# A residual graph layer on one core: rows moved between ScalarE, VectorE and GpSimd in its dense stage

## The chip, the core and the metric

One core of a Trainium2 chip runs the whole kernel. The metric is the device time of one execution, in microseconds (us). Five engines run side by side, each through its own queue in program order: TensorE (PE in the profile; its weight loads are PEld), VectorE (DVE), ScalarE (ACT), GpSimd (POOL) and SyncE (SP, which here only issues transfers). They meet through semaphores: an instruction waits until a counter has reached a value, and raises another when it has ended.

## The reference

100,000 nodes have 48 features each (`x`); 25,000 edges carry a message from `dst` to `src`. The part that this change touches comes after the edges:

```python
agg = segment_sum(msg, src)            # N x 48
tot = segment_sum(mj, src)             # N
agg = agg / clip(tot, 1e-08)[:, None]
x1  = h + agg
x1  = (x1 - mean(x1)) / sqrt(var(x1) + 1e-5) * gamma + beta     # over the 48 features
out = layernorm(h + x1)                                          # the same, without gamma and beta
```

## The kernel before

**Edge stage, up to about 647 us.** Messages are computed in chunks of 512 edges and added row by row into `sums`, a table in device memory of 49 columns (48 of `agg`, one of `tot`). The nodes' own rows meanwhile come into `xc`, centred. The change doesn't touch this stage.

**Dense stage, from there to the end.** The nodes are cut into 46 tiles (`NST`). A tile is 128 partitions by 17 rows (`CJ`) of 48 features, so one whole operation on a tile has 816 elements per partition. A tile passes through the engines over six turns. The function `turns` calls a body `turn_t(n, f, on)` of each engine for turn f = 0 to 51: the first ten turns are written out, 36 run as three rounds of a loop of 12, six are written out at the end. `on(lag)` is true where tile f - lag exists, so in one turn every engine works on several tiles of different age. The steps of one turn f, in each engine's own order:

- **SP** fetches tiles of `sums` into a ring of four (`fetch`) and stores finished tiles (`store`), which waits for both `s_o` and `s_op`.
- **VectorE**: in even turns the clamp and the reciprocal of `tot` for two tiles at once (L778, L782); the sum over features of tile f-4 (`vsum`, L789); the sums of squares `ss` (L798: of tile f-2's first norm and tile f-5's second in one instruction); `agg` times the reciprocal for tile f (L805); the reciprocal `rs` of both deviations (L815); gamma on the rows of tile f-3 from `GA` on (L821); the last scaling of tile f-5 on the rows from `OC` on (L827).
- **GpSimd**: the addition of `xc` to tile f-1 (L462); gamma on the first `GA` rows of tile f-3 (L466); `rs` times tile f-2 (L471), which waits for L815 of this turn.
- **TensorE**: for tile f-4, in a ring of three PSUM buffers (`ZRING`), it adds beta (L940) and `xc` (L941), then tile f-4 itself (L946, waits for gamma) and minus its mean (L951, waits for `vsum`). This is z, which both ScalarE and VectorE read. L940 waits until tile f-7 has been scaled out of the same buffer (`s_o`, `s_op`).
- **ScalarE**: the last scaling of tile f-6, one instruction of 48 elements for each row (L567, function `scaled`); the square root of both sums (L582, waits for L798 of this turn); the squares of tile f-1 (L588, waits for L462); the squares of z of tile f-4 (L593, two instructions, waits for L951).

ScalarE scales 12 of the 17 rows of a tile, eight before the square root and four behind it (`OA, OC = 8, 12`), VectorE the other five. Before its rows of a tile ScalarE waits until VectorE has done its own on that tile (`s_op`).

Of the kernel before, what the change touches and what calls it, by code (L numbers as in the profile page):

```python
# [5 lines left out]
ALU = mybir.AluOpType  # L6
# [6 lines left out]
P = 128  # L13
# [62 lines left out]
SET_TOTAL = 45  # L76
TRAIL = 9
FIRST = 13
OA, OC = 8, 12
GA = 12  # L80
ZRING = 3
UNROLL = 12
SPLIT = ((0, CA), (CA, CJ))
# [3 lines left out]
def gnn_resnorm(nc, x, table, src_row, dst_col, src_col, weight, attr, z_rows, z_before, w1, b1, w2, emb_t, adapt_t,  # L87
# [3 lines left out]
    with ctx:  # L91
# [184 lines left out]
        def row_z(q, a, b):  # L276

            n = int(a >= CA)
            return p_z[q][:, n, (a - n * CA) * H:(b - n * CA) * H].rearrange("p (j k) -> p j k", k=H)

        def turns(eng, body):

# [195 lines left out]
        def _(act):  # L478
# [84 lines left out]
            def scaled(f, h, a, b):  # L563

                q = f % TRING
                for j in range(a, b):
                    last = nc.scalar.activation(z_t[q][:, j, :], row_z(f % ZRING, j, j + 1)[:, 0, :], ACT.Copy,  # L567
                                                scale=rs[h][:, CJ + j, :])
                return last

            def turn_t(n, f, on):
                if on(6):
                    act.wait_ge(s_rs, n - 2)
                    act.wait_ge(s_out[(f - 6) % TRING], nth(n - 6, f - 6, TRING, 16))
                    act.wait_ge(s_op, n - 5)
                    scaled(f - 6, (f - 1) % 2, 0, OA)
                if on(2) or on(5):
                    a, b = 0 if on(2) else CJ, 2 * CJ if on(5) else CJ
                    act.wait_ge(s_ss, n - 1)
                    if f >= 3:  # L580
                        act.wait_ge(s_rs, n - 2)
                    nc.scalar.activation(sd[:, a:b, :], ss[:, a:b, :], ACT.Sqrt, scale=1.0 / H, bias=eps[:, :]).then_inc(s_sd, 1)  # L582
                if on(6):
                    scaled(f - 6, (f - 1) % 2, OA, OC).then_inc(s_o, 1)
                if on(1):
                    k, q = n - 1, (f - 1) % TRING
                    act.wait_ge(s_y, k + 1)
                    nc.scalar.activation(sq[:, 0:CJ, :], y_t[q], ACT.Square).then_inc(s_q1, 1)  # L588
                if on(4):
                    k, q = n - 4, (f - 4) % TRING  # L590
                    act.wait_ge(s_z, k + 1)
                    for a, b in SPLIT:
                        last = nc.scalar.activation(sq[:, CJ + a:CJ + b, :], row_z((f - 4) % ZRING, a, b), ACT.Square)  # L593
                    last.then_inc(s_q2, 1)

            turns(act, turn_t)


        @block.vector
        def _(dve):  # L600
# [164 lines left out]
                                   xc[:, lo:XJ, :], ALU.mult, ALU.add).then_inc(s_xd, 1)  # L765


            dve.wait_ge(s_agg[0], 32)
            V.tensor_copy(p_gam, gam[:, :, :]).then_inc(s_gam, 1)

            def turn_t(n, f, on):
                if on(0) and f % 2 == 0:
                    r, h = f % TRING, f // 2 % 2
                    for i in range(2):
                        dve.wait_ge(s_agg[r + i], nth(n, f, TRING, 32))
                    if f >= 2:
                        dve.wait_ge(s_rt, n)
                    V.tensor_scalar(p_rm, agg_all[:, r * CJ:(r + 2) * CJ, H:S], TOT_MIN, None, ALU.max).then_inc(s_rm, 2)  # L778
                    dve.wait_ge(s_rm, n + 2)
                    if f >= 4:  # L780
                        dve.wait_ge(s_t, n - 2)
                    V.reciprocal(p_rt[h], p_rm).then_inc(s_rt, 2)  # L782
                if on(4):
                    k, q, h = n - 4, (f - 4) % TRING, (f - 4) % 2
                    dve.wait_ge(s_v, k + 1)
# [13 lines left out]
                if on(0):  # L799
                    q, h, i = f % TRING, f // 2 % 2, f % 2  # L800
                    dve.wait_ge(s_rt, n + 1)
                    if f >= TRING:
                        dve.wait_ge(s_vs, n - (TRING - 1))
                        dve.wait_ge(s_pv, n - (TRING - 1))
                    V.tensor_tensor(y_t[q], agg_t[q][:, :, 0:H],  # L805
                                    p_rt[h][:, i * CJ:(i + 1) * CJ, :].broadcast_to([P, CJ, H]), ALU.mult).then_inc(s_t, 1)
                if on(2) or on(5):
                    a, b = 0 if on(2) else CJ, 2 * CJ if on(5) else CJ
                    dve.wait_ge(s_sd, n - 1)
                    if f >= 4 and f - 4 < NST:  # L810
                        dve.wait_ge(s_u, n - 3)
                    if f >= 7:
                        dve.wait_ge(s_o, n - 6)
                        dve.wait_ge(s_op, n - 6)
                    V.reciprocal(rs[f % 2][:, a:b, :], sd[:, a:b, :]).then_inc(s_rs, 1)  # L815
# [7 lines left out]
                if on(5):  # L823
                    k, q = n - 5, (f - 5) % TRING
                    dve.wait_ge(s_rs, n - 1)
                    dve.wait_ge(s_out[q], nth(k, f - 5, TRING, 16))
                    V.tensor_tensor(z_t[q][:, OC:CJ, :], row_z((f - 5) % ZRING, OC, CJ),  # L827
                                    rs[f % 2][:, CJ + OC:2 * CJ, :].broadcast_to([P, CJ - OC, H]), ALU.mult).then_inc(s_op, 1)

            turns(dve, turn_t)  # L830

# [182 lines left out]
```

## Time and profile before

| | |
|---|---|
| median of 3 runs | 898.4 us (898.3 to 900.92) |
| the profiled execution | 901.18 us, its span 899.3 us |
| busy in the span: TensorE | 648.1 us (72%) |
| VectorE | 614.2 us (68%) |
| ScalarE | 473.2 us (53%) |
| GpSimd | 734.5 us (82%) |
| busy in 680 to 860 us: TensorE, VectorE, ScalarE, GpSimd | 169.8, 173.5, 153.1, 174.8 of 180 us |
| granted TensorE clock in 680 to 860 us | 1.00 of 2.4 GHz |

The shares over the whole span mix two stages. The last line but one is for the steady part of the dense stage alone, where three engines are busy for over 94% of the time. There the engines' queues overlap two instructions in a row a little (a mean duration is longer than the distance from one start to the next), so distances between starts are used below, not sums of durations. The profiled execution is 2.8 us above the median.

### The profile page before, as it was taken

The numbers are of one execution on the slowest core, as the hardware profiler recorded it, in microseconds if no ns is written. First come the engines' busy times: TensorE is split into PE (matmuls) and PEld (weight loads), VectorE is DVE, ScalarE is ACT, GpSimd is POOL, SyncE is SP. The second block draws the span as 40 slices with busy tenths as digits, with TensorE's granted clock in tenths as the row PEclk, the third lists the DMA queues.
The fourth block names the chain that finished last, engine by engine and source line by source line (L and its number), as shares of the span: only waits on it lengthen the run. The fifth ranks groups of instructions, "written<-read, shape, count | busy, mean of one in ns | idle before, by whom it ended". The sixth has DMA issues, their size and how long they took to land.

```text
span 899.3 us, 13477 instructions
## 1 busy us (share of the span) xinstructions
PE 648.1 (72%) x3490; PEld 507.0 (56%) x3490; DVE 614.2 (68%) x2083; ACT 473.2 (53%) x1332; POOL 734.5 (82%) x551
## 2 busy tenths in 40 slices
PE   0667767767777768667784875787149999999996
PEld 0557657656676757556674765677024444444443
DVE  5565866666666667666563654567069999999994
ACT  0536544444444444444452533342028888888887
POOL 7777888888888888888888878785589999999992
PEclk9877876676666676776656555566559999999999
DMA  7996444444444444444444343422344454545422
GB/s 246 419 398 165 87 84 86 84 85 84 64 81 76 84 85 84 84 85 85 76 67 74 58 76 50 101 17 12 57 123 157 165 178 161 186 155 184 166 96 111
DMA packets 76097, 106.47 MB, mean 118 GB/s; under 512 B 36979, under 2 KB 55939, under 8 KB 74243
## 3 DMA queue, kind: packets, MB, share of 16 engines
q1 hardware_dynamic: 40416, 94.75, 31.5%
q0 software_dynamic: 34496, 9.96, 15.3%
q10 hardware_dynamic: 1122, 1.04, 0.4%
q8 instruction: 26, 0.43, 0.2%
q14 instruction: 37, 0.30, 0.1%
HBM read 61.92 MB, written 43.79 MB: 118 GB/s over the span
## 4 chain that ended last, share of the span: by engine, by line
POOL 40%; issue 19%; DMA 16%; DVE 9%; ACT 9%; PE 4%; SPq 2%; ACTq 1%; DVEq 0%; POOLq 0%
POOL sums L444 29%; DMA sums<-arena 11%; POOL arena L430 9%; DVE ss L798 8%; DMA sums<-xc 4%; ACT arena L567 4%; ACT arena L588 2%; ACT arena L593 2%; SPq L323 2%; PE ps L946 1%; PE ps L951 1%; PE ps L941 1%; DMA bet<-in_beta 1%; DMA arena<-sums 1%; POOL arena L462 0%
## 5 line engine op out<-in xcount | busy, mean ns | idle before, releaser
L444 POOL DMA_INDIRECT sums<-arena x196 | 311.3, 1588 | 70.8 <-issue 58.4
L430 POOL DMA_INDIRECT arena<-in_table,arena x196 | 197.2, 1006 | 59.6 <-issue 52.3
L892 PE MATMUL ps<-arena 128*128 128x196 bf16 x784 | 129.8, 355 | 97.8 <-ACT arena L502 97.3
L905 PEld LDWEIGHTS ps<-arena 128*128 128x128 f32 x980 | 172.6, 267 | 11.9 <-DVE arena L752 3.3
L892 PEld LDWEIGHTS ps<-arena 128*128 128x128 bf16 x784 | 108.4, 143 | 111.9 <-ACT arena L502 104.4
L905 PE MATMUL ps<-arena 128*128 128x49 f32 x980 | 166.0, 343 | 3.1 <-DVE arena L752 3.1
L502 ACT ACTIVATE arena<-arena 128x512 bf16<-128x512 int32 x196 | 129.7, 711 | 24.1 <-DMA arena<-in_attr 12.6
L567 ACT ACTIVATE arena<-ps,rs 128x48 f32<-128x48 f32 x552 | 116.2, 339 | 0.1
L509 ACT ACTIVATE arena<-ps,arena 128x512 bf16<-128x512 f32 x49 | 33.6, 686 | 154.9 <-PE ps L850 154.9
L698 DVE SCALAR_TENSOR_TENSOR arena<-arena 128x128 f32<-128x128 int32 x196 | 100.1, 548 | 0.0
L681 DVE SCALAR_TENSOR_TENSOR ps<-arena,ps 128x196 f32<-128x196 f32 x196 | 75.1, 424 | 35.0 <-PE ps L892 35.0
L462 POOL TENSOR_TENSOR arena<-arena,xc 128x816 f32<-128x816 f32 x46 | 88.1, 1915 | 9.7 <-DVE arena L805 9.7
L946 PE MATMUL ps<-arena,identf 128*128 128x480 f32 (+1 forms) x184 | 72.0, 515 | 32.3 <-POOL arena L466 32.3
L798 DVE TENSOR_REDUCE ss<-arena 128x34 f32<-128x1632 f32 (+1 forms) x49 | 85.4, 1742 | 7.8 <-ACT arena L593 4.1
L538 ACT ACTIVATE arena<-ps 128x196 f32<-128x196 f32 x49 | 16.4, 335 | 139.9 <-DMA sums<-arena 124.6
L941 PE MATMUL ps<-xc,identf 128*128 (+2 forms) x184 | 80.9, 526 | 0.0
L471 POOL TENSOR_TENSOR arena<-arena,rs 128x816 f32<-128x816 f32 x46 | 71.6, 1557 | 8.4 <-DVE rs L815 8.1
L951 PE MATMUL ps<-vsum,mean_w 128*128 128x480 f32 (+1 forms) x184 | 71.8, 513 | 0.0
L946 PEld LDWEIGHTS ps<-arena,identf 128*128 128x128 f32 x184 | 35.2, 192 | 61.8 <-issue 53.3
L529 ACT ACTIVATE arena<-ps,arena 128x48 f32<-128x48 f32 x196 | 59.9, 384 | 18.9 <-issue 12.6
L741 DVE TENSOR_TENSOR arena<-arena 128x4 int32<-128x4 f32 x49 | 8.1, 164 | 88.5 <-DMA sums<-arena 88.5
L850 PE MATMUL ps<-arena 128*128 128x128 bf16 x196 | 28.6, 296 | 52.6 <-DVE arena L674 52.4
(107 smaller groups left out, 1094.2 us busy)
## 6 DMA issues: line engine op xcount, KB each, us to landing
sums<-xc SPq DMA_DIRECT2D x14, 1372.0 KB, 22.8
out<-arena SPq DMA_DIRECT2D x45, 408.0 KB, 2.6
xc<-in_x SPq DMA_DIRECT2D x44, 408.0 KB, 4.5
arena<-in_src_row SPq DMA_DIRECT2D x49, 256.0 KB, 3.2
arena<-sums SPq DMA_DIRECT2D x45, 220.5 KB, 2.9
arena<-sums SPq DMA_DIRECT2D x45, 196.0 KB, 2.8
arena<-in_attr SPq DMA_DIRECT2D x49, 80.0 KB, 3.9
arena<-in_table,arena POOLq DMA_INDIRECT x196, 4.2
```

The lines of the kernel that those rows point to most:

```text
L430: pool.indirect_dma_start(tg[r][:, t, :], None, table, bass.IndirectOffsetOnAxis(ap=cols[:, g:g + 1], axis=0)).then_inc(s_tg[r], 16)
L444: pool.indirect_dma_start(sums, bass.IndirectOffsetOnAxis(ap=idx[r][:, t:t + 1], axis=0), agg[q][:, t, :], None, compute_op=ALU.add).then_ ...
L462: nc.gpsimd.tensor_tensor(y_t[q], y_t[q], xc[:, bass.ds(k * CJ, CJ), :], ALU.add).then_inc(s_y, 1)
L502: last = nc.scalar.activation(above[f % 2][:, k, :], row[f % RING], ACT.Sign, bias=edge[:, k:k + 1])
L567: last = nc.scalar.activation(z_t[q][:, j, :], row_z(f % ZRING, j, j + 1)[:, 0, :], ACT.Copy, scale=rs[h][:, CJ + j, :])
L698: last = V.scalar_tensor_tensor(mask[q][:, o:o + (t + 1) * P], row[r][:, 0:(t + 1) * P], srcf[:, bass.ds(c * C + t, 1)], tri[:, (C - 1 - t ...
L798: V.reduce_sum(ss[:, a:b, :], sq[:, a:b, :], axis=AX_X).then_inc(s_ss, 1)
L892: last = mm(p_look[g][:, b * ZW:(b + 1) * ZW], above[f % 2][:, k, t * P:(t + 1) * P], zdiff[:, k, :], start=(k == 0), stop=(k == ZK - 1))
L905: last = mm(p_agg[:, k * S:(k + 1) * S], mk[:, o:o + P], rhs[:, t, :], start=(t == k), stop=(t == C - 1))
L941: mm(row_z(w, a, b), identf[:, :], xc[:, bass.ds(k * CJ + a, b - a), :], start=False, stop=False)
L946: last = mm(row_z(w, a, b), identf[:, :], y_t[q][:, a:b, :], start=False, stop=False)
L951: last = mm(row_z(w, a, b), mean_w[:, :], vsum[h][:, a:b, :].broadcast_to([P, b - a, H]), start=False, stop=True)
```

## The change

Five edits, all in the dense stage:

1. ScalarE scales 14 rows of a tile (`OC = 14`) in one run ahead of the square root; `OA` is gone. VectorE scales the other three. The semaphore `s_o` rises at the end of that run.
2. ScalarE squares z (tile f-4) ahead of the squares of tile f-1; before it was the other way round.
3. Gamma: GpSimd takes 11 rows (`GA = 11`), VectorE six.
4. Tiles 0 and 1 have their clamp and reciprocal of `tot` singly; the copy of gamma into PSUM comes behind the first products of both, not ahead of everything.
5. Of the last two tiles ScalarE scales 8 and 3 rows (`OC_END`), VectorE 9 and 14, split at row 10 where the PSUM bank changes.

```diff
-OA, OC = 8, 12
-GA = 12
+OC = 14
+OC_END = (8, 3)
+GA = 11
...
+        def outs(f):
+
+            return OC_END[f - NST] if f >= NST - 2 else OC
...
                     act.wait_ge(s_op, n - 5)
-                    scaled(f - 6, (f - 1) % 2, 0, OA)
+                    scaled(f - 6, (f - 1) % 2, 0, outs(f - 6)).then_inc(s_o, 1)
...
-                if on(6):
-                    scaled(f - 6, (f - 1) % 2, OA, OC).then_inc(s_o, 1)
-                if on(1):
-                    k, q = n - 1, (f - 1) % TRING
-                    act.wait_ge(s_y, k + 1)
-                    nc.scalar.activation(sq[:, 0:CJ, :], y_t[q], ACT.Square).then_inc(s_q1, 1)
                 if on(4):
...
                     last.then_inc(s_q2, 1)
+                if on(1):
+                    k, q = n - 1, (f - 1) % TRING
+                    act.wait_ge(s_y, k + 1)
+                    nc.scalar.activation(sq[:, 0:CJ, :], y_t[q], ACT.Square).then_inc(s_q1, 1)
...
-            dve.wait_ge(s_agg[0], 32)
-            V.tensor_copy(p_gam, gam[:, :, :]).then_inc(s_gam, 1)
...
-                if on(0) and f % 2 == 0:
-                    r, h = f % TRING, f // 2 % 2
-                    for i in range(2):
+                if on(0) and (f < 2 or f % 2 == 0):
+                    a, b = (f, f + 1) if f < 2 else (0, 2)
+                    r, h = (f - f % 2) % TRING, f // 2 % 2
+                    for i in range(a, b):
                         dve.wait_ge(s_agg[r + i], nth(n, f, TRING, 32))
...
+                    if f == 1:
+                        V.tensor_copy(p_gam, gam[:, :, :]).then_inc(s_gam, 1)
...
-                    V.tensor_tensor(z_t[q][:, OC:CJ, :], row_z((f - 5) % ZRING, OC, CJ),
-                                    rs[f % 2][:, CJ + OC:2 * CJ, :].broadcast_to([P, CJ - OC, H]), ALU.mult).then_inc(s_op, 1)
+                    o = outs(f - 5)
+                    for a, b in SPLIT:
+                        a = max(a, o)
+                        if a < b:
+                            last = V.tensor_tensor(z_t[q][:, a:b, :], row_z((f - 5) % ZRING, a, b),
+                                                   rs[f % 2][:, CJ + a:CJ + b, :].broadcast_to([P, b - a, H]), ALU.mult)
+                    last.then_inc(s_op, 1)
```

ScalarE in the steady part, two turns before (L567 scaling, L582 square root, L588 squares of tile f-1, L593 squares of z):

```order
L567 ACTIVATE arena<-ps1,rs1 128x48 x8
L582 ACTIVATE sd<-ss,eps 128x34
L567 ACTIVATE arena<-ps1,rs1 128x48 x4
L588 ACTIVATE arena<-arena 128x816
L593 ACTIVATE arena<-ps0 128x480
L593 ACTIVATE arena<-ps0 128x336
L567 ACTIVATE arena<-ps2,rs0 128x48 x8
L582 ACTIVATE sd<-ss,eps 128x34
L567 ACTIVATE arena<-ps2,rs0 128x48 x4
```

and in the change (there L572 scaling, L587 square root, L592 squares of z, L597 squares of tile f-1):

```order
L572 ACTIVATE arena<-ps1,rs1 128x48 x14
L587 ACTIVATE sd<-ss,eps 128x34
L592 ACTIVATE arena<-ps0 128x480
L592 ACTIVATE arena<-ps0 128x336
L597 ACTIVATE arena<-arena 128x816
L572 ACTIVATE arena<-ps2,rs0 128x48 x14
L587 ACTIVATE sd<-ss,eps 128x34
```

Nothing stands between the square root and the squares now, and all scaling stands between the squares and the next square root.

VectorE at the start of the dense stage before, from the copy of gamma on:

```order
L769 COPY ps3<-gam 128x48
L778 TENSOR_SCALAR ps3<-arena 128x34
L782 RECIPROCAL ps3<-ps3 128x34
L805 TENSOR_TENSOR arena<-arena,ps3 128x816 x2
L778 TENSOR_SCALAR ps3<-arena 128x34
```

and in the change (L779 clamp, L784 reciprocal, L807 product, L810 copy of gamma):

```order
L779 TENSOR_SCALAR ps3<-arena 128x17
L784 RECIPROCAL ps3<-ps3 128x17
L807 TENSOR_TENSOR arena<-arena,ps3 128x816
L779 TENSOR_SCALAR ps3<-arena 128x17
L784 RECIPROCAL ps3<-ps3 128x17
L807 TENSOR_TENSOR arena<-arena,ps3 128x816
L810 COPY ps3<-gam 128x48
L779 TENSOR_SCALAR ps3<-arena 128x34
```

The product of tile 0 has only tile 0's own clamp and reciprocal ahead of it.

VectorE's last instructions before (`ps0` is the PSUM buffer of the last tile):

```order
L798 TENSOR_REDUCE ss<-arena 128x17
L815 RECIPROCAL rs1<-sd 128x17
L827 TENSOR_TENSOR arena<-ps2,rs1 128x240
L798 TENSOR_REDUCE ss<-arena 128x17
L815 RECIPROCAL rs0<-sd 128x17
L827 TENSOR_TENSOR arena<-ps0,rs0 128x240
```

and in the change:

```order
L800 TENSOR_REDUCE ss<-arena 128x17
L819 RECIPROCAL rs1<-sd 128x17
L835 TENSOR_TENSOR arena<-ps2,rs1 128x96
L835 TENSOR_TENSOR arena<-ps2,rs1 128x336
L800 TENSOR_REDUCE ss<-arena 128x17
L819 RECIPROCAL rs0<-sd 128x17
L835 TENSOR_TENSOR arena<-ps0,rs0 128x336 x2
```

The last scaling on VectorE has grown from 5 rows to 9 and 14, each in two instructions.

## Rows read from the trace of the kernel before

**Rows 1.** Stretches: length, busy us of PE, PEld, DVE, ACT, POOL; granted clock; DMA.
```profile
680.00:860.00 180.00, 169.80 (x512) 85.92 (x513) 173.54 (x257) 153.07 (x586) 174.76 (x110) 1.00 0.51 172
```

**Rows 2.** Timeline of VectorE, turns 25 to 27: start, length, line, tile.
```profile
770.66 1.85 DVE L798 TENSOR_REDUCE ss<-arena 128x34 f32<-128x1632 f32 x1
772.62 1.00 DVE L805 TENSOR_TENSOR arena<-arena,ps 128x816 f32<-128x816 f32 x1
773.54 0.36 DVE L815 RECIPROCAL rs<-sd 128x34 f32<-128x34 f32 x1
...
774.07 0.39 DVE L827 TENSOR_TENSOR arena<-ps,rs 128x240 f32<-128x240 f32 x1
...
774.97 0.95 DVE L789 TENSOR_REDUCE vsum<-arena 128x17 f32<-128x816 f32 x1
775.83 1.84 DVE L798 TENSOR_REDUCE ss<-arena 128x34 f32<-128x1632 f32 x1
777.59 0.99 DVE L805 TENSOR_TENSOR arena<-arena,ps 128x816 f32<-128x816 f32 x1
...
779.35 0.99 DVE L789 TENSOR_REDUCE vsum<-arena 128x17 f32<-128x816 f32 x1
780.45 1.85 DVE L798 TENSOR_REDUCE ss<-arena 128x34 f32<-128x1632 f32 x1
```

**Rows 3.** Timeline of ScalarE over turn 26; idle time before an instruction in brackets.
```profile
777.71 0.33 ACT L582 ACTIVATE sd<-ss,eps 128x34 f32<-128x34 f32 x1 [0.97 <-DVE ss L798]
777.93 0.85 ACT L567 ACTIVATE arena<-ps,rs 128x48 f32<-128x48 f32 x4
778.67 0.90 ACT L588 ACTIVATE arena<-arena 128x816 f32<-128x816 f32 x1
779.44 0.92 ACT L593 ACTIVATE arena<-ps 128x480 f32<-128x480 f32 x2
780.22 1.67 ACT L567 ACTIVATE arena<-ps,rs 128x48 f32<-128x48 f32 x8
```

**Rows 4.** Timeline of VectorE, the sums of squares of turns 6 and 44.
```profile
677.05 1.84 DVE L798 TENSOR_REDUCE ss<-arena 128x34 f32<-128x1632 f32 x1
...
864.37 1.84 DVE L798 TENSOR_REDUCE ss<-arena 128x34 f32<-128x1632 f32 x1
```

**Rows 5.** Timeline of TensorE: first block of turns 27, 47, 48.
```profile
778.93 0.36 PE L940 MATMUL ps<-bet_k,ones 65*128 65x480 bf16 x1 [0.48 <-ACT arena L567]
...
876.73 0.36 PE L940 MATMUL ps<-bet_k,ones 65*128 65x480 bf16 x1
...
881.35 0.36 PE L940 MATMUL ps<-bet_k,ones 65*128 65x480 bf16 x1
```

**Rows 6.** Groups of instructions, 680 to 860 us: busy, mean ns of one.
```profile
L462 POOL TENSOR_TENSOR arena<-arena,xc 128x816 f32<-128x816 f32 x37 | 70.9, 1916 | 0.0
...
L466 POOL TENSOR_TENSOR arena<-arena,gam 128x576 f32<-128x576 f32 x36 | 50.6, 1405 | 0.0
```

**Rows 7.** Timeline of VectorE at the start of the dense stage.
```profile
650.24 0.21 DVE L769 COPY ps<-gam 128x48 f32<-128x48 f32 x1 [21.80 <-DMA arena<-sums]
653.26 0.22 DVE L778 TENSOR_SCALAR ps<-arena 128x34 f32<-128x34 f32 x1 [2.81 <-DMA arena<-sums]
```

**Rows 8.** Timeline of GpSimd at the start of the dense stage.
```profile
655.09 3.77 POOL L462 TENSOR_TENSOR arena<-arena,xc 128x816 f32<-128x816 f32 x2 [9.67 <-DVE arena L805]
660.11 1.56 POOL L471 TENSOR_TENSOR arena<-arena,rs 128x816 f32<-128x816 f32 x1 [1.25 <-DVE rs L815]
...
664.85 1.56 POOL L471 TENSOR_TENSOR arena<-arena,rs 128x816 f32<-128x816 f32 x1
```

**Rows 9.** Timeline of TensorE at the start of the dense stage.
```profile
665.03 3.06 PE L946 MATMUL ps<-arena,identf 128*128 128x480 f32 x4 [32.28 <-POOL arena L466]
```

**Rows 10.** Timeline of ScalarE at the end of the span.
```profile
892.94 3.43 ACT L567 ACTIVATE arena<-ps,rs 128x48 f32<-128x48 f32 x16
```

**Rows 11.** Timeline of VectorE at the end of the span.
```profile
893.44 0.41 DVE L827 TENSOR_TENSOR arena<-ps,rs 128x240 f32<-128x240 f32 x1
```

More of the change, by code:

```diff
@@ L777, in turn_t @@
                         dve.wait_ge(s_rt, n)
-                    V.tensor_scalar(p_rm, agg_all[:, r * CJ:(r + 2) * CJ, H:S], TOT_MIN, None, ALU.max).then_inc(s_rm, 2)
-                    dve.wait_ge(s_rm, n + 2)
+                    V.tensor_scalar(p_rm[:, a * CJ:b * CJ, :], agg_all[:, (r + a) * CJ:(r + b) * CJ, H:S], TOT_MIN, None,
+                                    ALU.max).then_inc(s_rm, b - a)
+                    dve.wait_ge(s_rm, n + (b - a))
                     if f >= 4:
                         dve.wait_ge(s_t, n - 2)
-                    V.reciprocal(p_rt[h], p_rm).then_inc(s_rt, 2)
+                    V.reciprocal(p_rt[h][:, a * CJ:b * CJ, :], p_rm[:, a * CJ:b * CJ, :]).then_inc(s_rt, b - a)
                 if on(4):
```

## The prediction

> **What bounds the kernel now.** I read the page first for the stage: all five edits lie behind about 647 us, in the dense stage. Then the table by stretches for its steady part [rows 1]: of 180 us TensorE is busy for 169.8, VectorE for 173.5, GpSimd for 174.8, ScalarE for 153.1. Three engines have little to give and ScalarE has 27 us, so the question is which waits hold the other three. For that I read the timelines of the engines beside each other over one pair of turns, odd then even, since VectorE has the clamp and reciprocal of `tot` only in even turns.
>
> The pair from `ss` of turn 25 to `ss` of turn 27 takes 780.45 - 770.66 = 9.79 us [rows 2]. It is 5.17 from odd to even and 4.62 from even to odd. What limits each half:
>
> - Even to odd is ScalarE's chain [rows 3]. Its square root follows `ss` of turn 26 at 777.71 (after 0.97 of idleness), then four scaled rows (0.74 to the next start), the squares of tile f-1 (0.77), those of z (0.78); the next eight rows start at 780.22, and `ss` of turn 27, which waited for the squares, at 780.45. So the four rows behind the square root lie on this path, while ScalarE idled ahead of it.
> - Odd to even is VectorE's own work. It has two waits in the pair: 0.20 ahead of L805 in the odd turn (1.96 from `ss` to L805 at 770.66, 1.76 at 775.83), and 0.24 ahead of `ss` (1.10 from L789 to L798 at 779.35, 0.86 at 774.97). Without them its pair is 9.79 - 0.44 = 9.35 us.
> - TensorE's block for a tile is 881.35 - 876.73 = 4.62 us where nothing holds it [rows 5], 9.24 for a pair. In the steady part it also waits, 0.48 ahead of L940 for ScalarE's rows (the four behind the square root: 777.93 + 0.85 = 778.78, start of L940 778.93, so 0.15 from one to the other).
> - GpSimd, where it never waits, has 664.85 - 660.11 = 4.74 us a turn [rows 8], 9.48 a pair.
>
> So four engines have floors of 9.35, 9.48, 9.24 and less for a period of 9.79, and the excess comes from ScalarE's order. From `ss` of turn 6 to that of turn 44 [rows 4] there are 864.37 - 677.05 = 187.3 us: 19 pairs of 9.79 are 186.0, and 1.3 belong to the starts of the loop's three rounds.
>
> **The change, part by part.**
>
> *14 rows in one run, and z squared first.* A run of four rows takes 0.85 us and one of eight 1.67 [rows 3], so a further row costs (1.67 - 0.85) / 4 = 0.205. Fourteen take about 1.67 + 6 x 0.205 = 2.90 us; the next instruction starts 0.11 before the end of a run (0.85 against 0.74), so 2.79 in the queue. ScalarE's turn becomes 2.79 + 0.22 (square root) + 0.77 + 0.78 = 4.56, 9.12 a pair: it gets the least slack it can have below TensorE's 9.24, but is not the bound. What it gains is the place: the rows now run while VectorE sums. From the end of the squares, `ss` is over after 1.94 (0.09 + 1.85), the rows after 2.9 less the overlap, so the square root comes about 0.8 us later than `ss` allows. Of that, VectorE hides most: it has L805 between `ss` and `rs`, 0.92 to the next start, so that `rs` came 2.88 after the start of `ss` before (773.54 - 770.66 [rows 2]). Now the square root starts about 2.6 to 2.7 after the end of the squares, ends 0.33 later, and `rs` follows at about 2.95 to 3.05: a wait of 0.1 to 0.2 in place of the 0.20 that VectorE now has ahead of L805. That wait for L946 goes, because `s_o` now rises before the square root and TensorE's block starts earlier. The wait of 0.24 ahead of `ss` in the even half goes too: the four rows, 0.74, are gone from behind the square root.
>
> Two things can be late next. The squares of z, now first, wait for L951, with the squares of tile f-1 and the next 14 rows queued behind them. The loop is: rows 2.90, 0.15 to L940, block 4.62, about 0.04 to the squares, both squares 1.55, rows again. That is 9.26 for two turns, just the level of TensorE's own 9.24, so TensorE and ScalarE can run locked at about 4.63 a turn. And GpSimd waits for `rs` before L471, with the addition L462 and gamma L466 behind it; it is the next item that has to shrink.
>
> *Gamma: one row from GpSimd to VectorE.* L462 and L466 differ by 240 elements and 1.916 - 1.405 = 0.511 us [rows 6], 2.13 ns an element, so 48 elements are 0.10 us. Of other kinds of tiles it could be 1.405 / 12 = 0.12 or, were the time fixed, 0. I take 0.10: GpSimd's pair is 9.48 - 0.20 = 9.28. VectorE pays: L805 with 816 elements takes 1.00 and L827 with 240 takes 0.39 [rows 2], 1.06 ns an element, 0.05 a row. The sixth gamma row adds 0.05, the two output rows given away save 0.10. VectorE's pair is 9.35 - 0.10 = 9.25.
>
> *The steady period.* Floors are now 9.24 (TensorE), 9.25 (VectorE), 9.28 (GpSimd), 9.12 (ScalarE), loop 9.26. Four engines at one level don't run without any wait; the one that I can place is that of `rs` for the later square root in the odd turn, 0.1 to 0.2. I take 9.28 + 0.17 = 9.45. That is 0.34 less than 9.79, over 19 pairs **6.5 us**. The ends: at the floor of 9.25 it is 10.3 us; at 9.79, if the waits only change place, 0. Below nothing it goes only under the rivals.
>
> *First two tiles singly.* Tile 0 had landed at 650.24, when the copy of gamma that waits for it ran; tile 1 only at 653.26 [rows 7]. Tile 0's product can start at 650.24 + about 0.6 (clamp and reciprocal) = 650.9 and end at 651.9, so GpSimd adds tile 0 to 653.8 and not from 655.09 on [rows 8]. This is not all won. Tile 1 still comes at 653.26: its product ends at 654.9, GpSimd adds it to 656.8 and is then free, where before its L462 pair lasted to 655.09 + 3.77 = 658.86. `rs` of tile 0: squares to 654.7, but VectorE is with tile 1, the copy of gamma and the reciprocals of tiles 2 and 3 until 655.6; sum 1.0, square root 0.35, then L805 of tile 2 is in front of it to 657.5, `rs` to 657.75. L471 starts at 657.8 instead of 660.11: **2.3 us**. From here the fill follows as before, 0.10 shorter by the gamma row, and longer by the new order of squares: in turn 4 the squares of tile f-1 were done while z was awaited; now they come behind z, 0.8 later, on the way to the next `ss`. VectorE, itself waiting then for L946 (which gates L805), hides about half. Net **2.0 us**; the ends are 1.2 and 2.4.
>
> *Last two tiles.* The end is a chain: `rs` of the last tile, then VectorE's five rows 893.44 to 893.85 [rows 11], then ScalarE, which waits for them, with 12 rows. The 16 of the row [rows 10] are four of the tile before and these 12; they end at 892.94 + 3.43 = 896.37, 2.52 after VectorE's. Now VectorE does 14 rows in two instructions: 0.39 + 2 x 0.05 = 0.50 for seven rows each, together 0.95, to 894.40; ScalarE starts 0.12 later and does three rows, 0.85 - 0.2 = 0.65, to 895.2. That saves **1.2 us**. The eight rows of the tile before still stand ahead of the square root as they did, and its other rows on VectorE (nine, about 0.7) end long before `ss` of turn 50. TensorE runs without a gap in the last turns, 4.62 a block, before and now.
>
> **Sum.** 6.5 + 2.0 + 1.2 = 9.7 us. Of the profiled execution, 901.2, this makes 891.5; the median before is 898.4, and 898.4 - 9.7 = **888.7 us**.
>
> **Rivals.**
>
> *The waits change place.* The body gains nothing or little: `rs` waits for the square root in every turn, GpSimd behind it, and the pair stays between 9.65 and 9.79. For it: the square root does come 0.8 later after `ss`, and L471 waited already for `rs` (1.25 in [rows 8]). Against it: what VectorE does in between covers all but 0.2. It gives 0 to 2.7 from the body and 3.2 from the ends, 892.5 to 895.2, say 894.
>
> *ScalarE becomes the bound.* If a row in a long run costs more than 0.205, its turn grows by 14 times the excess. At 0.23 a row the turn is 4.9, the pair 9.8, the body's gain is gone and the time is about 895; at 0.25 the turn is 5.1, and 19 pairs of 10.3 cost 9 us, less 3.2. Against it speaks the run at the end: 12 of the 16 rows from 893.97 (0.12 behind VectorE's end) to 896.37 are 2.40, so eight more than a run of four cost (2.40 - 0.85) / 8 = 0.19 each. The Trainium skill, "ScalarE: Activation LUTs", section "What ACT_TABLE_LOAD costs", prices an activation with one pointer operand at 186 + 93 ns and 0.833 ns an element, with about 93 ns overlapped by the next: 0.226 us for 48 elements, 3.16 for 14. By that ScalarE's turn would be 4.93, its pair 9.87, and the time some 897. The trace is below that price, 0.19 to 0.205, and the sum goes by the trace.
>
> *Slower: TensorE at its lower clock.* In the steady part the granted clock is 1.00, 2.4 GHz. Where TensorE began, after 32 us of idleness, four matmuls of L946 took 3.06 us alone [rows 9], two thirds of the 4.62 that the whole block of fourteen takes at full clock. At 1.2 GHz a block takes 9.2, and each one costs 4.5 us, as no engine then covers it. Three such blocks turn 9.7 into a loss of over 3. TensorE gets denser here, not sparser, and the last turns before, without a gap, kept the clock; so this is unlikely.
>
> *The change doesn't do what it says*: ScalarE's queue as compiled is in the new order, so I give it nothing.
>
> **Chances.** Forecast (885 to 892) 0.70; the waits change place (892 to 895.5) 0.17; ScalarE the bound or other losses in the body that eat the ends too (within 895.5 to 901) 0.08; slower by the clock or by a row of 0.25 us and more 0.05. About 0.3%, 2.7 us, is what a measurement of this kernel can tell from no change: faster is then below 895.7, 0.87; the same 0.08; slower 0.05. The range that holds 8 of 10 takes in the floor of the body (10.3 + 3.2 gives 884.9) and most of the second case: 884.9 to 894.0.
>
> **What would show it.** In the profile after: pairs of `ss` at 9.45 us and not 9.79; ScalarE's idle time ahead of the square root gone and its busy share in the steady part near 95%; some idle time on VectorE ahead of `rs`, released by the square root, of 0.1 to 0.2 a turn; runs of 14 rows of 2.8 to 2.9 us; GpSimd's gamma at about 1.30; the squares of z released by L951. GpSimd's first L462 near 651.9 and its first L471 near 657.8, if the edge stage ends at the same time. At the end VectorE's two instructions of about 0.5, then three rows. Pairs of 9.7 or more, or a ScalarE without any idle time in them, make the forecast wrong.

## The result and the profile after

| | before | changed |
|---|---|---|
| median beside the prediction | 898.3 us (5 runs, 897.94 to 900.92) | 883.15 us (5 runs, 882.12 to 886.16) |
| ratio, 95% interval | | 0.9834 [0.9815, 0.9853] |
| the profiled execution, its span | 901.18, 899.3 | 886.16, 884.3 |

The kernel is faster by 15.1 us where 9.7 were forecast, and the time lies below the range (884.9 to 894.0). In two more sets of runs the changed kernel came to 885.92 and 887.13, by ratios of 0.9859 [0.9836, 0.9883] and 0.9866 [0.9842, 0.9891]; the three gains, 15.1, 13.1 and 11.3, have a mean of 13.2.

The stretch table of the steady part after; the columns are those of [rows 1], here 170 us:

```profile
680.00:850.00 170.00, 166.76 (x508) 83.76 (x508) 166.87 (x255) 163.55 (x652) 168.30 (x109) 1.00 0.53 177
```

All four engines are above 96%: TensorE 98%, VectorE 98%, ScalarE 96% (85% before), GpSimd 99%, and the clock stayed at 2.4 GHz. VectorE's timeline over a pair of turns, odd then even, against [rows 2]:

```profile
762.56 1.84 DVE L800 TENSOR_REDUCE ss<-arena 128x34 f32<-128x1632 f32 x1
764.32 1.00 DVE L807 TENSOR_TENSOR arena<-arena,ps 128x816 f32<-128x816 f32 x1
765.23 0.36 DVE L819 RECIPROCAL rs<-sd 128x34 f32<-128x34 f32 x1
...
767.48 1.84 DVE L800 TENSOR_REDUCE ss<-arena 128x34 f32<-128x1632 f32 x1
769.24 0.99 DVE L807 TENSOR_TENSOR arena<-arena,ps 128x816 f32<-128x816 f32 x1
770.15 0.36 DVE L819 RECIPROCAL rs<-sd 128x34 f32<-128x34 f32 x1
...
771.86 1.84 DVE L800 TENSOR_REDUCE ss<-arena 128x34 f32<-128x1632 f32 x1
```

The pair is 771.86 - 762.56 = 9.30 us, before 9.79. From `ss` to L807 it is 1.76 in both turns: the 0.20 for TensorE is gone. From L807 to `rs` it is 0.91 in both, as short as L807 allows: the wait for the square root that the forecast put there doesn't occur. ScalarE in the same turns, against [rows 3]:

```profile
761.85 2.79 ACT L572 ACTIVATE arena<-ps,rs 128x48 f32<-128x48 f32 x14
764.44 0.41 ACT L587 ACTIVATE sd<-ss,eps 128x34 f32<-128x34 f32 x1
764.67 0.98 ACT L592 ACTIVATE arena<-ps 128x480 f32<-128x480 f32 x2
765.45 0.97 ACT L597 ACTIVATE arena<-arena 128x816 f32<-128x816 f32 x1
766.22 2.88 ACT L572 ACTIVATE arena<-ps,rs 128x48 f32<-128x48 f32 x14
769.35 0.33 ACT L587 ACTIVATE sd<-ss,eps 128x34 f32<-128x34 f32 x1 [0.26 <-DVE ss L800]
```

The first turn shown has no idle time and takes 766.22 - 761.85 = 4.37; the 14 rows take 2.79, and 2.59 to the next start. Once a pair the square root still waits 0.26 for `ss`: VectorE is the later of the two. GpSimd runs back to back at 4.65:

```profile
761.30 1.56 POOL L476 TENSOR_TENSOR arena<-arena,rs 128x816 f32<-128x816 f32 x1
...
765.95 1.56 POOL L476 TENSOR_TENSOR arena<-arena,rs 128x816 f32<-128x816 f32 x1
```

`ss` of turns 6 and 44, against [rows 4]:

```profile
673.21 1.83 DVE L800 TENSOR_REDUCE ss<-arena 128x34 f32<-128x1632 f32 x1
...
851.80 1.84 DVE L800 TENSOR_REDUCE ss<-arena 128x34 f32<-128x1632 f32 x1
```

That is 178.6 us in place of 187.3. The last four blocks of TensorE:

```profile
858.39 0.36 PE L949 MATMUL ps<-bet_k,ones 65*128 65x480 bf16 x1
...
862.85 0.37 PE L949 MATMUL ps<-bet_k,ones 65*128 65x480 bf16 x1
...
867.55 0.36 PE L949 MATMUL ps<-bet_k,ones 65*128 65x480 bf16 x1
...
872.01 0.37 PE L949 MATMUL ps<-bet_k,ones 65*128 65x480 bf16 x1
```

Two of the three distances are 4.46, shorter than the 4.62 that [rows 5] seemed to show as TensorE's own. The trace of the kernel before has such a distance too, right behind [rows 5], from the block at 881.35 to the next:

```profile
885.82 0.37 PE L940 MATMUL ps<-bet_k,ones 65*128 65x480 bf16 x1
```

That is 4.47.

At the start of the dense stage, against [rows 7] and [rows 8], VectorE:

```profile
649.22 0.19 DVE L779 TENSOR_SCALAR ps<-arena 128x17 f32<-128x17 f32 x1 [21.41 <-DMA arena<-sums]
...
651.50 0.19 DVE L779 TENSOR_SCALAR ps<-arena 128x17 f32<-128x17 f32 x1 [0.74 <-DMA arena<-sums]
...
653.92 0.22 DVE L779 TENSOR_SCALAR ps<-arena 128x34 f32<-128x34 f32 x1 [0.76 <-DMA arena<-sums]
```

GpSimd there:

```profile
650.84 1.90 POOL L467 TENSOR_TENSOR arena<-arena,xc 128x816 f32<-128x816 f32 x1 [6.42 <-DVE arena L807]
...
656.63 1.56 POOL L476 TENSOR_TENSOR arena<-arena,rs 128x816 f32<-128x816 f32 x1 [1.61 <-DVE rs L819]
```

Tile 0 is taken as soon as it lands. In the third row VectorE waits 0.76 again, for tiles 2 and 3. At the end, against [rows 10] and [rows 11], VectorE:

```profile
879.64 0.92 DVE L835 TENSOR_TENSOR arena<-ps,rs 128x336 f32<-128x336 f32 x2
```

ScalarE, behind it:

```profile
880.67 0.68 ACT L572 ACTIVATE arena<-ps,rs 128x48 f32<-128x48 f32 x3 [1.37 <-DVE arena L835]
```

ScalarE ends at 881.35, 2.95 before the end of the span (before 2.93).

**Where the 15.0 us between the two spans are.** Tile 0 landed 1.0 us sooner (649.22, before 650.24): the edge stage, which is the same code. From that landing to `ss` of turn 6 it takes 23.99 us, before 26.81: 2.8. From there to turn 44, 8.7. From turn 44 to the end, 32.5 against 34.9: 2.4.

### The profile page after: what moved, and what is told of

The parts are those of the page before. It is cut to its first block and busy times, and to the rows that moved or that the text cites. A ratio compares the mean times of both kernels' runs of the same rounds, so it can differ in the third digit from the quotient of the medians.

```text
span 884.3 us, 13554 instructions
## 1 busy us (share of the span) xinstructions
PE 642.6 (73%) x3490; PEld 502.4 (57%) x3490; DVE 609.5 (69%) x2087; ACT 485.2 (55%) x1407; POOL 730.1 (83%) x551
## 5 line engine op out<-in xcount | busy, mean ns | idle before, releaser
L914 PEld LDWEIGHTS ps<-arena 128*128 128x128 f32 x980 | 170.3, 264 | 12.2 <-DVE arena L755 3.5
L914 PE MATMUL ps<-arena 128*128 128x49 f32 x980 | 163.7, 340 | 3.4 <-DVE arena L755 3.4
L572 ACT ACTIVATE arena<-ps,rs 128x48 f32<-128x48 f32 x627 | 126.1, 376 | 1.6 <-DVE arena L835 1.6
```

The costliest lines, as they stand in the source:

```text
L914: last = mm(p_agg[:, k * S:(k + 1) * S], mk[:, o:o + P], rhs[:, t, :], start=(t == k), stop=(t == C - 1))
```

## The experiments

Four kernels ran beside each other and beside the kernel before, three times. The kernel before came to 897.33 us in the first group, 898.97 in the second and 898.40 in the third. Each profiled execution is compared by the same three distances: landing of tile 0 to `ss` of turn 6 (fill), turn 6 to 44 (body), turn 44 to the end of the span (end).

### First group: what moved the body

**b_onerun**: the kernel before with ScalarE's rows in one run, nothing else.

```diff
-                    scaled(f - 6, (f - 1) % 2, 0, OA)
+                    scaled(f - 6, (f - 1) % 2, 0, OC).then_inc(s_o, 1)
...
-                if on(6):
-                    scaled(f - 6, (f - 1) % 2, OA, OC).then_inc(s_o, 1)
```

> The kernel before with one edit: ScalarE's 12 rows in one run ahead of the square root, s_o raised at its end; nothing behind the square root. Theory A (in the kernel before, the four rows behind the square root held both the squares and TensorE's next block, even in the last turns, so TensorE's own block is shorter than 4.62 us): the pair of turns falls from 9.79 to about 9.48, GpSimd's 2 x 4.74; in turns 45 to 49 the distance between blocks falls from 4.62 to about 4.46; time 898.3 - 19 x 0.31 - 1.2 = 891.2. Theory B (the prediction's step: 4.62 is TensorE's own block): the same pair, but blocks stay at 4.62 in the last turns and the time is about 892.4.

892.16 us, ratio 0.9926 [0.9900, 0.9951]. The body is 180.7, so 6.6 of the 8.7 us come from the place of the rows alone. Pairs are 9.39 at the start of a round of the loop and up to 9.52 at its end. GpSimd has no idle time at all in the body, and the body is its 38 turns of 4.75 or 4.76. GpSimd in the last turns:

```profile
863.71 1.55 POOL L471 TENSOR_TENSOR arena<-arena,rs 128x816 f32<-128x816 f32 x1
...
868.45 1.55 POOL L471 TENSOR_TENSOR arena<-arena,rs 128x816 f32<-128x816 f32 x1
```

TensorE in the same turns:

```profile
866.71 0.37 PE L938 MATMUL ps<-bet_k,ones 65*128 65x480 bf16 x1
...
871.46 0.37 PE L938 MATMUL ps<-bet_k,ones 65*128 65x480 bf16 x1
...
875.92 0.37 PE L938 MATMUL ps<-bet_k,ones 65*128 65x480 bf16 x1
```

GpSimd takes 4.74 and TensorE's blocks, which wait for its gamma rows, 4.75. The next block begins at 875.92, 4.46 later, where GpSimd had no more to do ahead of it. So theory A is right that the block itself is 4.46, and both expectations missed that GpSimd would hold the last turns at 4.75. The end is 34.8, only 0.1 shorter than before: the last block ends 0.93 sooner after `ss` of turn 44 (25.14, before 26.07), but ScalarE's end is 6.70 behind that block instead of 5.93, since 12 rows of the tile before, not eight, stand ahead of the last square root.

**a_split**: the changed kernel with 8 rows ahead of the square root and 6 behind it.

```diff
-                    scaled(f - 6, (f - 1) % 2, 0, outs(f - 6)).then_inc(s_o, 1)
+                    lo = min(8, outs(f - 6))
+                    last = scaled(f - 6, (f - 1) % 2, 0, lo)
+                    if lo == outs(f - 6):
+                        last.then_inc(s_o, 1)
...
+                if on(6) and outs(f - 6) > 8:
+                    scaled(f - 6, (f - 1) % 2, 8, outs(f - 6)).then_inc(s_o, 1)
                 if on(4):
```

> The changed kernel with ScalarE's rows split again: 8 ahead of the square root, 6 behind it, s_o after those. Theory A (the place of the rows is what the body gained by): the chain square root, six rows, squares, sums is 0.22 + 1.13 + 1.55 + 0.1 + 1.85 = 4.9 us in every turn, the pair about 9.8 to 10.0 and the time 883 + 19 x 0.6 = 892 to 896. Rival (the balance of rows between VectorE and GpSimd is what it gained by, the order of ScalarE's queue is covered): pair at most 9.4, time within 2 us of 883.

905.02 us, ratio 1.0066 [1.0040, 1.0092]: with the same 14 rows, at the old place, the kernel is slower than before. Most pairs are 10.09 to 10.16, and the body is 193.9.

```profile
763.76 0.32 ACT L590 ACTIVATE sd<-ss,eps 128x34 f32<-128x34 f32 x1 [0.39 <-DVE ss L805]
763.99 1.24 ACT L572 ACTIVATE arena<-ps,rs 128x48 f32<-128x48 f32 x6
765.18 0.91 ACT L597 ACTIVATE arena<-ps 128x480 f32<-128x480 f32 x2
```

Six rows stand between the square root and the squares, where [rows 3] has four. The mechanism is theory A's, its price higher than expected (15.3 us more in the body than in the changed kernel, 0.8 a pair and not 0.6). VectorE waits 0.43 to 0.49 ahead of one `ss` in each pair, for the squares.

**a_light**: the changed kernel with work left out, to find the next floor.

```diff
-y_t[q][:, 0:GA, :], y_t[q][:, 0:GA, :], gam[:, :, :].broadcast_to([P, GA, H])
+y_t[q][:, 0:8, :], y_t[q][:, 0:8, :], gam[:, :, :].broadcast_to([P, 8, H])
...
-                    V.reduce_sum(ss[:, a:b, :], sq[:, a:b, :], axis=AX_X)
+                    V.reduce_sum(ss[:, a:b, :], sq[:, a:b, 0:40], axis=AX_X)
```

> The changed kernel with work left out: GpSimd multiplies only 8 rows by gamma (rows 8 to 10 get none), VectorE sums only 40 of the 48 squares; about 0.3 us less a turn for each. Asks for the next floor under the pair of 9.30. Theory A (no loop between ScalarE and TensorE binds; ScalarE's own queue is next): pair 9.0 to 9.05, time 883 - 19 x 0.27 = 878. Rival (the prediction's loop of rows, block and squares is 9.26 and binds together with 4.62 a block): pair stays at 9.25 to 9.3, time 882 to 883.

882.68 us, body 175.8, pairs mostly 9.19 to 9.26 with VectorE and GpSimd idle in between. TensorE, blocks of two turns:

```profile
762.70 0.36 PE L949 MATMUL ps<-bet_k,ones 65*128 65x480 bf16 x1
...
765.84 1.53 PE L960 MATMUL ps<-vsum,mean_w 128*128 128x480 f32 x4
...
771.92 0.36 PE L949 MATMUL ps<-bet_k,ones 65*128 65x480 bf16 x1
```

ScalarE between them:

```profile
767.41 0.91 ACT L592 ACTIVATE arena<-ps 128x480 f32<-128x480 f32 x2
...
768.98 2.80 ACT L572 ACTIVATE arena<-ps,rs 128x48 f32<-128x48 f32 x14
```

This is the loop of the prediction: block from 762.70 to 765.84 + 1.53 = 767.37, squares at 767.41, rows at 768.98 to 771.78, next block but one at 771.92: 9.22 us for two turns, where the sum gave 9.26. With gamma and the sums made shorter, this is the next floor, 0.07 below the pairs of the changed kernel. Theory A, which I wrote against it, is wrong: ScalarE's own queue (2 x 4.37) is not the next floor. Note that the block counts 4.67 here, from its start to its last result, though the following block can start after 4.46.

**a_squares**: the changed kernel with the squares in the old order.

```diff
+                if on(1):
+                    k, q = n - 1, (f - 1) % TRING
+                    act.wait_ge(s_y, k + 1)
+                    nc.scalar.activation(sq[:, 0:CJ, :], y_t[q], ACT.Square).then_inc(s_q1, 1)
                 if on(4):
```

(and the same four lines taken away behind it)

> The changed kernel with the two squares of ScalarE in the old order (tile f-1 first, z second). Theory A: the squares stand back to back either way and z is there in time, so the pair stays at 9.30; in turn 4 the squares of tile f-1 are done while z is awaited, which brings ss of turn 5 forward by up to 0.8: 882.5 to 883. Rival (z first matters in the body, since z's squares then wait less on TensorE's next block): pair 9.4 or more, time 885 and up.

Body 178.6 and pairs of 9.28 to 9.30, those of the changed kernel: in the body the order of the squares is worth nothing, as theory A says. The time, 887.03, is 3.9 above the first measurement of the changed kernel, which was made in another set of runs, but within 1.1 of the other two; it says nothing against theory A. In turns 4 to 6 the old order is ahead by 0.25 (below).

### Second group: fill, end, and GpSimd's share

**after_again**: the changed kernel, unedited.

> The changed kernel once more, as reference for its neighbours on the same chip. 882 to 885; pair of turns 9.30. Its edge stage is that of the kernel before; tile 0's landing has so far been between 648.4 and 651.0 in six profiled executions of different kernels, and if that is spread of one execution, this one lies anywhere in it.

885.92 us, just above what was expected; body 178.6, end 32.5, fill 24.5.

**a_head**: the changed kernel with tiles 0 and 1 inverted together and the copy of gamma ahead.

```diff
+            dve.wait_ge(s_agg[0], 32)
+            V.tensor_copy(p_gam, gam[:, :, :]).then_inc(s_gam, 1)
+
...
-                if on(0) and (f < 2 or f % 2 == 0):
-                    a, b = (f, f + 1) if f < 2 else (0, 2)
+                if on(0) and f % 2 == 0:
+                    a, b = (0, 2)
...
-                    if f == 1:
-                        V.tensor_copy(p_gam, gam[:, :, :]).then_inc(s_gam, 1)
```

> The changed kernel with the first two tiles inverted together and gamma copied ahead of them, as before. Theory A (the fill gained by tile 0 not waiting for tile 1): from tile 0's landing to ss of turn 6 it takes 24.0 + 2.3 to 2.8 = about 26.5 us, time up by 2.5, to 885.5. Rival (the fill got shorter through the gamma row and the new order of squares): 24.5 at most, time up by under 1.

888.76 us (885.56 to 890.50); fill 25.2. Tile 1's landing differs between executions (1.9 to 3.0 behind tile 0's), and both versions wait for it, so the first `ss` is best counted from there. It starts 4.67 behind it here, as in the kernel before, before_again and b_onerun (4.68, 4.69, 4.67), and 3.03 to 3.24, on average 3.09, in the eight executions with only tiles 0 and 1 singly and whole sums: 1.6 us. This is theory A's mechanism at less than the size expected (2.3 to 2.8).

**a_tail**: `OC_END = (14, 14)`.

```diff
-OC_END = (8, 3)
+OC_END = (14, 14)
```

> The changed kernel with 14 rows of the last two tiles on ScalarE too. The end of the changed kernel came 2.4 us sooner after ss of turn 44 than before. Theory A (half of that is the rows of the last tile, half TensorE's earlier last blocks): from ss of turn 44 to the end of the last block it stays at 24.8; behind it VectorE's 3 rows 0.3, then 14 rows 2.8 in place of 0.92 and 0.68, so 1.5 us more, 884.5. Rival (the last tiles' rows do it all): the last block ends about 1.2 later too, 886.

888.76 us, end 35.2. From `ss` of turn 44 to the end of the last block it stays at 24.84 (before 26.07), so those 1.2 us have nothing to do with the last tiles' rows: theory A. Behind it the price is 2.6, not 1.5, so with 14 rows on ScalarE to the last tile the end would be longer than the 34.9 of the kernel before. I had counted the last tile's 14 rows and forgotten that six more rows of the tile before stand ahead of the last square root (1.1 us).

**a_ga12**: GpSimd has its twelfth gamma row back.

```diff
-GA = 11
+GA = 12
```

> The changed kernel with GpSimd's twelfth gamma row given back. Theory A (GpSimd, back to back at 4.65, sets the pair of 9.30): 4.75 a turn, pair 9.50, time up by 19 x 0.2 = 3.8, to 887. Theory B (VectorE or the loop of ScalarE and TensorE sets it): VectorE has 0.05 less a turn, pair 9.2 to 9.3, time 881 to 883.

889.0 us, body 180.5. Most pairs take 9.50 to 9.53: GpSimd sets them. But five of 20 (from turn 5 on), the first two and one behind each round's start, are 9.20 to 9.31, and those that contain a round's start (9.72, 9.88, 9.85) are no longer than in the changed kernel (9.76, 9.94, 9.91). So only 1.9 us are lost, not 3.8. GpSimd shows no idle time in this body (38 turns of 4.75 are 180.5), while in the changed kernel it waits four times, 1.7 us in all, for VectorE's `rs`. What VectorE does at the start of a round in the changed kernel:

```profile
747.27 0.22 DVE L779 TENSOR_SCALAR ps<-arena 128x34 f32<-128x34 f32 x1 [0.39 <-issue]
747.71 0.38 DVE L784 RECIPROCAL ps<-ps 128x34 f32<-128x34 f32 x1 [0.22 <-DVE ps L779]
```

GpSimd behind it:

```profile
752.00 1.56 POOL L476 TENSOR_TENSOR arena<-arena,rs 128x816 f32<-128x816 f32 x1 [0.58 <-DVE rs L819]
```

VectorE loses 0.61 there with no other engine to wait for. With twelve rows GpSimd has fallen behind by then, works on through this time, and VectorE waits for it again (0.15 to 0.24 a pair) only later in the round. The body of a_ga12 is also nearly that of b_onerun (180.7), so of the 8.7 us of the change 6.6 are the place of the rows, 0.2 the two rows more on ScalarE, and 1.9 the gamma row.

### Third group: the other side, spread, and a further version

**a_ga10**: one more gamma row to VectorE.

```diff
-GA = 11
+GA = 10
```

> The changed kernel with one more gamma row moved from GpSimd to VectorE. With 12 rows on GpSimd the pair was 9.51, with 11 it is 9.29. Theory B (VectorE, without any wait in the pair, is at its own floor of 9.29 and sets it): 0.10 more a pair, 9.39, time up by 1.9. Theory A (GpSimd alone sets it): pair at most 9.30, no change.

886.98 us, pairs of 9.39 throughout except at the starts of rounds, body 180.2. VectorE has no wait in them, and GpSimd waits 0.23 to 0.26 for `rs` in each. The median is that of the changed kernel beside it (887.13, below), so the 1.6 us more in the body show in the traces only. So VectorE sets the pair at 10 rows, GpSimd at 12; at 11, the change's choice, they stand at 9.29 and 9.30 and meet.

**before_again**: the kernel before, unedited.

> The kernel before once more. Sum of the dense stage's gains so far is 12.5 us (8.7 between ss of turns 6 and 44, 2.4 behind, about 1.4 in front), the medians differ by 15.1 on one chip and 13.1 on another. If the rest is spread of the edge stage, of tile 1's landing and of the time at which TensorE's clock rises, then this run has the body at 187.3 and the end at 34.9 as before, while the first fetch, tile 1's landing behind tile 0's (3.02 before, 2.0 to 2.4 in all others) and the first L951 (1.7 to 2.9) fall anywhere; if tile 1 lands 3.0 behind again, that is a property of the kernel before.

898.34 us (10 runs). Body 187.4, end 35.0, as before. Tile 1 landed 2.60 behind tile 0 (3.02 before, 1.9 to 2.4 in the others), so 3.02 did not recur; b_onerun, with the same start of the dense stage, has 2.36. The first group of minus the mean, TensorE's second four matmuls, in the kernel before:

```profile
667.89 2.72 PE L951 MATMUL ps<-vsum,mean_w 128*128 128x480 f32 x4
```

In before_again:

```profile
666.22 2.54 PE L951 MATMUL ps<-vsum,mean_w 128*128 128x480 f32 x4
```

In the changed kernel beside the prediction:

```profile
664.31 2.22 PE L960 MATMUL ps<-vsum,mean_w 128*128 128x480 f32 x4
```

In after_third (below):

```profile
663.56 1.73 PE L960 MATMUL ps<-vsum,mean_w 128*128 128x480 f32 x4
```

In a_best (below):

```profile
662.66 2.89 PE L963 MATMUL ps<-vsum,mean_w 128*128 128x480 f32 x4
```

The same four matmuls take 1.7 to 2.9 us, by where in them TensorE's clock rises; the four ahead of them took 3.06 in every execution. In stretches (the third figure from the end is the granted clock, 0.50 for 1.2 GHz and 1.00 for 2.4), after_third is at the full clock 3.5 us after its first matmul of this stage at 660.71:

```profile
664.21:664.91 0.70, 0.70 (x4) 0.39 (x3) 0.70 (x2) 0.00 (x0) 0.70 (x1) 1.00 0.00 0
```

In a_best, whose first matmul starts at 659.80, the clock is still at the lower level for the whole 5.0 us behind it:

```profile
659.80:664.80 5.00, 5.00 (x7) 2.50 (x8) 3.50 (x6) 0.31 (x1) 5.00 (x4) 0.50 0.00 0
```

The whole fill shifts with it. Taken off, the distance from `ss` of turn 4 to that of turn 6 is 8.44 to 8.49 in the four executions with the old order of squares and 8.68 to 8.78 in those with the new one (a_light, with its shorter sums, left aside): squaring z first costs about 0.25 in the fill.

**after_third**: the changed kernel again.

> The changed kernel a third time, beside the kernel before and a further version. Median 13 to 15 below the kernel before; body 178.6, end 32.5; first fetch between 645 and 648.

887.13 us (883.45 to 888.09), 11.3 below the kernel before and so outside what I expected; body 178.6, end 32.6, first fetch at 645.34. **a_best**, beside it:

```diff
-OC_END = (8, 3)
+OC_END = (6, 0)
...
-                    scaled(f - 6, (f - 1) % 2, 0, outs(f - 6)).then_inc(s_o, 1)
+                    if outs(f - 6):
+                        scaled(f - 6, (f - 1) % 2, 0, outs(f - 6)).then_inc(s_o, 1)
+                    else:
+                        act.sem_inc(s_o, 1)
...
-                if on(0) and (f < 2 or f % 2 == 0):
-                    a, b = (f, f + 1) if f < 2 else (0, 2)
+                if on(0) and (f < 4 or f % 2 == 0):
+                    a, b = (f % 2, f % 2 + 1) if f < 4 else (0, 2)
```

> The changed kernel with two edits of its own kind: tiles 2 and 3 inverted singly too, and of the last two tiles ScalarE scales 6 and none, VectorE 11 and 17. Theory: ss of turn 2 no longer waits for tile 3 (0.7 us); at the end VectorE's 17 rows take about 1.1 and nothing follows, where 14 rows, the pass to ScalarE and 3 rows took 1.7; two rows fewer ahead of the last square root bring it forward by 0.3. Together 1.5 us below the changed kernel. Rival: the landings of tiles 2 and 3 gate the fill however they are waited for, and VectorE's 17 rows from PSUM are slower than summed: 0.5 us or less.

883.65 us (882.82 to 883.94), ratio to the kernel before 0.9831 [0.9816, 0.9847], the changed kernel beside it 0.9866 [0.9842, 0.9891]. The first `ss` comes 4.48 after tile 0's landing (5.29 beside it), the end is 31.7 (32.6). VectorE's last two instructions:

```profile
878.02 1.07 DVE L838 TENSOR_TENSOR arena<-ps,rs 128x480 f32<-128x480 f32 x2
```

Nothing follows them but the store. The end is 0.9 shorter, as the theory has it. Of the 0.8 at the first `ss`, half is the edit and half that tile 1 landed 0.37 sooner behind tile 0 than beside it; by turn 4 what is left of the edit is 0.4. The body is 0.3 shorter (178.3), at the starts of the rounds. The difference of the medians, 3.5, is more than these 1.6; the intervals of the two ratios overlap, so the rest isn't shown to be the edits'.

## Why the prediction was wrong, and where it was right

The direction and the mechanism held: the rows behind ScalarE's square root were on the path, and moving them gave the most. Three terms of the sum were mis-sized, each by a step that can be named.

- **The steady period (6.5 us forecast, 8.7 measured).** The floors that mattered were nearly right: VectorE 9.25 (measured 9.29), GpSimd 9.28 (9.30), loop of rows, block and squares 9.26 (9.22), the last in part by luck, since its block is 4.67 from start to last result and its rows 2.80, where 4.62 and 2.90 were summed. TensorE's own (9.24) is 8.92 and ScalarE's (9.12) 8.74. The step that failed is "a wait of 0.1 to 0.2 in place of the 0.20 that VectorE now has ahead of L805", from which 9.45 came. I had put `ss` right behind the squares, as in the odd turns before, and so the square root later than VectorE needs it. With VectorE as the slowest engine, `ss` is not held by the squares: in the pair shown they end by 766.42 and `ss` starts at 767.48, after 1.1 us of VectorE's other work, and the 14 rows run in that time. The measured wait there is nothing. An engine whose own work sets the period has no wait in it; the one that is faster waits, here ScalarE, 0.26 once a pair. The 0.1 to 0.2 didn't follow from the prediction's own figures either: it set 2.95 to 3.05, counted from the end of the squares, against 2.88, counted from the start of `ss` 0.09 later and with the old 0.20 still in it. From one point and without that 0.20 they give 0.18 to 0.28. And 9.79 was not the usual pair before: most are 9.76 (now 9.29), so 19 pairs bring 8.9, and the starts of the rounds and other longer turns cost 1.9 before, not 1.3, and 2.1 now: 8.7.
- **The end (1.2 forecast, 2.4 measured).** The last tiles' rows brought the 1.2 that were summed (from the last block's end to ScalarE's end 4.72 against 5.93). The step that failed is "TensorE runs without a gap in the last turns, 4.62 a block, before and now". Before, L940 at 876.73 stood 0.15 behind the end of ScalarE's four rows at 876.58, the same distance that the prediction itself gives for turn 27:

```profile
875.73 0.85 ACT L567 ACTIVATE arena<-ps,rs 128x48 f32<-128x48 f32 x4
```

No idle time was shown, because the modelled end of the previous matmuls (876.72) covered it. TensorE's block is 4.46, and the 4.47 behind [rows 5] was in the trace before. The block of turn 45 started 3.10 after `ss` of turn 44 before and 1.82 now, since `s_o` no longer waits for rows behind the square root. This head start of 1.28 is what was won; the pace is the same, 18.35 us for the four distances before and 18.39 now. a_tail shows that this half is independent of the last tiles' rows, b_onerun that the earlier block comes with the move of the rows (1.80 there), though with twelve gamma rows on GpSimd only 0.93 of it reached the last block.
- **The fill (2.0 forecast, 2.8 in this pair of profiles, 1.5 from the edits).** Counted from tile 1's landing, and without the four matmuls in which the clock rises, the way to `ss` of turn 6 takes 21.07 and 21.08 in the two executions of the kernel before, and 19.49, 19.67 and 19.49 in the three of the changed one. Inverting singly gave 1.6, not 2.3: the step that failed took tiles 2 and 3 as landed, where VectorE waits 0.76 for them. Gamma's row gave 0.10, as summed (from `ss` of turn 2 to that of turn 4 it is 7.84 in a_ga12 and 7.74 in the changed kernel). The order of squares cost 0.25, not 0.4. Of the 2.8, 0.7 is tile 1's landing and 0.5 TensorE's clock, both different in any two executions.

Body 8.7, end 2.4 and fill 1.5 are 12.6 us. Against the medians' 15.1, 13.1 and 11.3 that is inside their spread, and the profiled executions show of what the spread consists: the first fetch was issued between 645.2 and 647.9 us in unchanged code, tile 1's landing varied by 1.1, the clock's rise by 1.2. What made the first comparison the largest of the three beyond that I have not tried to find. Two of the three medians lie in the forecast's range; the recorded one does not. The terms were too small by 2.9 us in sum, body and end by 3.4 and the fill too large by 0.5. The lower end of the range, a gain of 13.5, would have held the 12.6 that the steps add up to, but it left nothing for the spread of one set of runs, which here is about 2 us to either side.

The smaller steps: runs of 14 rows took 2.79 to 2.88 us (2.8 to 2.9 forecast), but only 2.59 to the next start where 2.79 was summed, 0.185 a row; GpSimd's eleven gamma rows 1.31 (1.30); ScalarE's busy share 96% (near 95% forecast); TensorE's clock stayed. By the price in the Trainium skill, "ScalarE: Activation LUTs", section "What ACT_TABLE_LOAD costs", 14 rows would fill ScalarE's queue for an estimated 3.16 us. The trace after has 2.59, and the measurement decides.

## What to carry to other kernels

Work of a busy but not limiting engine belongs where it waits, not between an event that others wait for and the next: a_split and the changed kernel give every engine the same work and differ by 18 us from `ss` of turn 6 to the end (15.3 in the body, 2.7 behind it). Before taking a distance between starts for an engine's own floor, look whether each start stands a constant pass-on time (here 0.15 us) behind another engine's end; idle time of zero doesn't exclude that. And when engines are balanced, compute first the turn of the slowest one without waits and the loops that lead through several engines. Where the loops are shorter, as here (9.22 against 9.29 and 9.30), put no wait on the slowest engine and let the others wait. Where a loop is longer, every engine waits somewhere, as in the kernel before (9.76, with no engine's own work above 9.51).

## What the hardware showed that I had not expected

TensorE's clock rises at a time that differs from one execution to the next: after the idle stretch ahead of the dense stage the first four matmuls took 3.06 us each time at a granted clock of 0.50, the next four 1.7 to 2.9, and the rest of the kernel is shifted by that. And the starts of the second and third round of the loop cost 0.6 us each (9.94 and 9.91 for pairs of 9.29), the first 0.5. It is VectorE that loses this time, 0.39 ahead of L779 and 0.22 ahead of L784 in the rows under a_ga12; what its queue does there no row shows. An engine that was behind VectorE, GpSimd in a_ga12, catches up in this time.
